# Cross-attention and routed FFN on one core: the first batch's slot list from comparisons and products, a fourth load buffer, the bias row made earlier

## Chip, core and metric

The kernel runs on 1 core of one Trainium2 chip. The metric is the time on the device in microseconds, the median of several runs. The core's engines work side by side, each through its own queue in order: TensorE (PE) for matrix products and turns (transposes by a product with the identity), VectorE (DVE), ScalarE (ACT), GpSimd (POOL), and SyncE (SP), which here only issues transfers. They wait for each other by semaphores.

## What is computed

The reference, cut to what matters (x is 4 x 1024 x 512, the context 4 x 2048 x 512, 8 heads of 64, all float32; the mask is all ones):

```python
x = x + attention(layernorm(x), ctx, mask, Wq, Wkv, Wo)      # softmax(q k^T / 8) v, then @ Wo
z = layernorm(x)
light = gelu(rmsnorm(z) * gamma_l @ w1_l.T + b1_l) @ w2_l.T + b2_l          # 512 -> 256 -> 512, every token
s = z @ routing_token                                                      # 4 x 1024
scores = coor_descent(s, n_iters=50, k=576, eps=1.0)                       # 50 rounds of a logsumexp and a relu
selected_scores, selected_indices = top_k(scores, 512)                     # 512 of 1024 tokens in each batch
routed = take_along_axis(z, selected_indices)
heavy = gelu(rmsnorm(routed) * gamma_h @ w1_h.T + b1_h) @ w2_h.T + b2_h     # 512 -> 2048 -> 512
out = x + light + zeros.at[selected_indices].set(heavy)
```

## The kernel before

All products are made of two parts: each operand is split into a high half (rounded by ACT or POOL, `_hi`) and a low half (the rest, by DVE, `_lo`), and PE adds three of the four products, hi-hi, lo-hi and hi-lo. An operation in the trace on `b_` tiles is the attention, on `c_` tiles the output projection and norm, on `d_` tiles the light FFN and the routing, on `e_` tiles the heavy FFN.

**Attention.** There are 8 passes (`it` = 0 to 7), one for each batch and half of the heads; even passes are first halves. A pass loads six chunks of 512 columns in the order of `ORDER` (line 108): chunks 0, 1, 3 and 5 of the context, chunks 2 and 4 of x. In an even pass chunks 2 and 4 are rows of x, which DVE normalises (`moments` L902, L910, `normalise` L919), PE turns (L1004), ACT copies, and SP stores as xnT; in an odd pass they are read from xnT. `RAW_SLOT` (line 109) names the buffer of each chunk: chunk 1 shares raw_0 with chunks 0 and 4. A chunk's high half is made at L486 (ACT), its low half at L492 (DVE), then PE projects it (L76), four tiles of 12 or 24 products for a context chunk, two for x, into four banks in turn. A bank is free again when DVE has made the low half of what was in it (L536 for k, L540 for v). Then come 16 blocks (`j`) of scores (L1019), softmax, turns (L1039) and weighted values (L1054).

`load_chunk` (SP) waits before each transfer: chunks 2 and 3 for `pv_done` of the whole pass before (raw_1 and raw_2 lie over its probabilities), the others for `x_lo`, the low half of the chunk that had the buffer. Chunk 0 of the next pass is loaded at block 2, chunk 1 in block 15, between the store of that block's reciprocals (r_row, after a wait on `inverted`) and their reading back for all partitions (r_all). After that SP goes through the next pass's two masks, chunk 2, chunk 3, chunk 4.

DVE's queue at the start of an even pass: low half of chunk 1, statistics of chunk 2, low halves of chunk 0's projected tiles, normalising chunk 2.

**Projection and norm** run over 8 chunks of 512 tokens (`c`), four tiles each. SP goes through them with the load of x two chunks ahead and the store of z; at `c == LCHUNKS - 2` it also issues `light.sp`, which is `start_sp`: z of chunk 0 (waits for `o_is_lo` 6), gamma, b1, z of chunk 1 (waits for `o_is_lo` 7), the bias b2 into partitions 0 and 32, two columns of the heavy FFN. In the last chunk PE puts the turns of z's first chunk behind its second and third tile, and ACT and DVE split them (L1257, L1271).

**Light FFN and routing.** For each chunk c: hidden (two tiles of 12 products), turns of chunk c + 1, result of chunk c - 1 (four tiles of 7 products, the first of which is `pick` times `bias_row`, a product that adds b2 in two halves). POOL makes the low half of the hidden values (L1337). The row of b2 is split by ACT (L1428, L1429) and DVE (L1564); PE waits for it (`bias_made` 4) ahead of the first hidden tile. DVE runs the rounds of the routing between its other work: L1485, L1488, L1490 are one round, ten rounds (nine in the last) form a base with an exponent (L1423) at its start and a logarithm (L1436) at its end, both on ACT. After five bases ACT stores the scores (L1445), POOL spreads the first batch's row over all partitions (L1347), and DVE ranks the batch's 1024 tokens, 8 tiles of 128 (L1140, L1143, L1145, sums at L1156 to L1160).

The slot list is the inverse of the ranks: for each of the 512 chosen tokens, in order of rank, its row number and its weight (`pay`). POOL scatters the pairs by rank into DRAM, one indirect transfer for each of 8 tiles (L1166), makes g_lo of the last chunk, waits until all have landed, loads the first 512 pairs back into `slot` (L1357), and gathers the rows of z by them (L1363, four transfers). PE turns the gathered rows (L1827) and the heavy FFN begins.

## Time and profile before

| | us |
|---|---|
| median of 3 runs | 2569.99 |
| lowest and highest | 2565.67, 2571.32 |
| the profiled execution | 2566.34 |
| its span, first to last instruction | 2564.6 |
| PE busy | 2466.4 (96%) |
| DVE busy | 2007.3 (78%) |
| ACT busy | 1752.4 (68%) |
| POOL busy | 719.0 (28%) |

The span splits into the 8 attention passes (to about 1944 us), the projection (to about 2037), light FFN and routing (to about 2175), and the heavy FFN. The mean granted clock of PE is 0.986 of full speed. Times in the rows are from the start of the span. PE overlaps a product's end with the next one's beginning, so the durations of neighbouring rows sum to a little more than the time between their starts; the time between starts is the cost.

### The profile page before, as it was taken

Reading aid. Unit: us, or ns where it says so; the run is one execution under the profiler, and the core shown is the slowest. Engines: PE = TensorE matmul, PEld = TensorE weight load, DVE = VectorE, ACT = ScalarE, POOL = GpSimd, SP = SyncE. Lnnn points to the kernel's source line nnn. Section 1 sums busy time; section 2 is a strip of 40 time slices with the busy share of each in tenths; the row PEclk is TensorE's granted clock in tenths of the full one; section 3 lists DMA queues with packets and bytes.
Section 4 is the critical chain, followed back from the end, with each engine's and each line's share of the span. In section 5 each row is a group of like instructions: output and inputs, shape, how many; then the busy total and the mean of one; then the engine's idle time right before and its main releaser. Section 6 shows DMA issues by size and latency. Waiting matters only on the chain.

```text
span 2564.6 us, 43294 instructions
## 1 busy us (share of the span) xinstructions
PE 2466.4 (96%) x15584; PEld 2194.9 (86%) x15584; DVE 2007.3 (78%) x3842; ACT 1752.4 (68%) x3168; POOL 719.0 (28%) x951
## 2 busy tenths in 40 slices
PE   7999999999999999999999999999999798899997
PEld 6899899889988998899899889988998676688886
DVE  7899799889988997898899889988997695652232
ACT  6788688778877886888588778877886662111110
POOL 1254133304431441144133404331341012330110
PEclk9999999999999999999999999999999899899999
DMA  5123232313232214222231313231227666310100
GB/s 220 44 63 97 100 102 40 110 56 108 40 122 68 57 42 138 82 50 42 99 100 40 109 56 108 41 123 35 55 36 238 216 236 207 125 50 1 50 33 17
DMA packets 119323, 227.97 MB, mean 89 GB/s; under 512 B 33442, under 2 KB 43714, under 8 KB 115012
## 3 DMA queue, kind: packets, MB, share of 16 engines
q1 hardware_dynamic: 98980, 173.73, 22.7%
q0 software_dynamic: 20080, 51.45, 6.6%
q8 instruction: 124, 2.03, 0.4%
q14 instruction: 91, 0.75, 0.2%
q10 hardware_dynamic: 48, 0.02, 0.0%
HBM read 164.14 MB, written 61.00 MB: 88 GB/s over the span
## 4 chain that ended last, share of the span: by engine, by line
PE 85%; DVE 7%; DMA 3%; issue 2%; ACT 2%; POOL 1%; SPq 0%; DVEq 0%; ACTq 0%; POOLq 0%
PE b_ps L1019 18%; PE b_ps L76 17%; PE b_ps L1054 17%; PE b_ps L1039 17%; PE e_ps L76 7%; PE e_ps L1860 7%; DVE b_xs L492 1%; DVE b_probs L864 1%; DVE b_ptlo L877 1%; DMA b_raw<-x 1%; PE d_ps L76 1%; PE b_ps L1004 1%; DMA slots<-pay,place 0%; ACT b_pthi L772 0%; DVE d_least L1485 0%
## 5 line engine op out<-in xcount | busy, mean ns | idle before, releaser
L877 DVE TENSOR_TENSOR b_ptlo<-b_ps,b_pthi 128x512 fp32r<-128x512 f32 x1024 | 658.4, 684 | 101.5 <-ACT b_pthi L772 89.7
L772 ACT ACTIVATE b_pthi<-b_ps 128x512 fp32r<-128x512 f32 x1024 | 594.5, 596 | 147.3 <-PE b_ps L1039 114.3
L1039 PE MATMUL b_ps<-ident,b_probs 128*128 128x128 f32 x4096 | 593.3, 273 | 4.0 <-DVE b_ptlo L877 2.1
L1054 PE MATMUL b_ps<-b_pthi,b_vs 128*128 128x256 f32 x2048 | 589.9, 314 | 6.9 <-DVE b_ptlo L877 6.9
L761 ACT ACTIVATE b_probs<-b_probs,b_lowest 128x1024 f32<-128x1024 f32 x512 | 585.2, 1143 | 4.8 <-DVE b_lowest L864 4.6
L1054 PE MATMUL b_ps<-b_ptlo,b_vs 128*128 128x256 f32 x2048 | 526.3, 282 | 0.0
L1039 PEld LDWEIGHTS b_ps<-ident,b_probs 128*128 128x128 f32 x4096 | 475.2, 140 | 43.1 <-issue 6.9
L1054 PEld LDWEIGHTS b_ps<-b_pthi,b_vs 128*128 128x128 f32 x2048 | 387.5, 189 | 15.1 <-DVE b_ptlo L877 10.1
L1054 PEld LDWEIGHTS b_ps<-b_ptlo,b_vs 128*128 128x128 f32 x2048 | 391.6, 191 | 5.3
L864 DVE CUSTOM_DVE_ANT_0 b_probs<-b_ps,b_mask_add,b_lowest 128x1024 f32<-128x1024 f32 x256 | 327.6, 1280 | 30.6 <-DVE b_lowest L864 28.5
L1019 PE MATMUL b_ps<-b_ks,b_qhi 128*128 128x512 f32 x1024 | 333.3, 407 | 8.2 <-DVE b_lowest L864 8.2
L1019 PE MATMUL b_ps<-b_ks,b_qlo 128*128 128x512 f32 x1024 | 319.0, 392 | 0.0
L727 POOL TENSOR_TENSOR b_o_sum<-b_o_both 64x256 f32<-64x256 f32 x128 | 92.6, 724 | 797.1 <-ACT b_o_both L782 796.4
L864 DVE CUSTOM_DVE_ANT_0 b_probs<-b_ps,b_mask_add 128x1024 f32<-128x1024 f32 x256 | 311.2, 1216 | 0.0
L1738 ACT ACTIVATE e_g<-e_ps,heavy_b 128x512 f32<-128x512 f32 x64 | 44.1, 689 | 301.2 <-PE e_ps L76 301.2
L1019 PEld LDWEIGHTS b_ps<-b_ks,b_qlo 128*128 128x128 f32 x1024 | 192.3, 188 | 44.6
L76 PE MATMUL b_ps<-b_xs,b_whi 128*128 128x512 f32 x768 | 202.6, 398 | 23.4 <-DVE b_ks L536 11.4
L76 PEld LDWEIGHTS b_ps<-b_xs,b_whi 128*128 128x128 f32 x768 | 144.3, 192 | 55.2 <-issue 24.6
L1760 DVE CAST e_g_hi<-e_g 128x512 fp32r<-128x512 f32 x64 | 27.8, 434 | 208.7 <-ACT e_g L1738 208.7
L1019 PEld LDWEIGHTS b_ps<-b_ks,b_qhi 128*128 128x128 f32 x1024 | 166.8, 190 | 28.2 <-DVE b_lowest L864 15.0
L492 DVE TENSOR_TENSOR b_xs<-b_raw,b_xs 128x512 fp32r<-128x512 f32 x196 | 147.9, 806 | 49.9 <-ACT b_xs L486 49.5
L670 POOL TENSOR_SCALAR b_mask_add<-b_mask_in 128x2048 bf16<-128x2048 uint8 x64 | 123.6, 1932 | 197.3 <-DMA b_mask_in<-mask 160.6
(182 smaller groups left out, 3706.0 us busy)
## 6 DMA issues: line engine op xcount, KB each, us to landing
b_raw<-ctxT SPq DMA_DIRECT2D x32, 1024.0 KB, 6.0
b_mask_in<-mask SPq DMA_DIRECT2D x64, 256.0 KB, 4.3
b_whi<-w_split SPq DMA_DIRECT2D x7, 1536.0 KB, 11.6
b_wlo<-w_split SPq DMA_DIRECT2D x7, 1536.0 KB, 15.0
w_split<-b_piece_hi POOLq DMA_DIRECT2D x76, 128.0 KB, 2.6
w_split<-b_piece POOLq DMA_DIRECT2D x76, 128.0 KB, 3.3
b_raw<-x SPq DMA_DIRECT2D x8, 1024.0 KB, 8.0
xnT<-b_raw SPq DMA_DIRECT2D x8, 1024.0 KB, 4.6
```

Of the source, the lines that this page charges most:

```text
L76: ins = pe.matmul(out, w, m, start=(n == 0), stop=last and n == len(pairs) - 1, skip_group_check=True)
L492: last = dve.tensor_tensor(xs[:, c % 2, 1, n], raws[RAW_SLOT[c]][:, n, :], f32(xs[:, c % 2, 0, n]), ALU.subtract)
L670: pool.tensor_scalar(mask_add[:, nb % 2 * NT + nt, :], mask_in[:, nt, :], -1.0, BIG, ALU.add, ALU.mult).then_inc(mask_made, 1)
L727: pool.tensor_tensor(o_sum[:, s, :], o_both[:, s, 0, :], o_both[:, s, 1, :], ALU.add).then_inc(o_summed, 1)
L761: act.activation(piece, piece, ACT.Exp, bias=lowest[:, s, 1:2], scale=-1.0, accum_out=sums[:, s, c:c + 1]).then_inc(exped, 1)
L772: act.activation(pthi[:, g % RING, :], ps[:, TB + g % TBANKS, :], ACT.Copy).then_inc(pt_hi, 1)
L864: dve.tensor_tensor_reduce(out=probs[:, s, c * 1024:(c + 1) * 1024], in0=ps[:, SB + 2 * (k % 2):SB + 2 * (k % 2) + 2, :].rearrange("p a n ...
L877: dve.tensor_tensor(ptlo[:, g % RING, :], ps[:, TB + g % TBANKS, :], f32(pthi[:, g % RING, :]), ALU.subtract).then_inc(pt_lo, 1)
L1019: last = pe.matmul(ps[:, SB + 2 * (k % 2) + m, :], q[:, h, row:row + P], ks[:, h, col:col + CH], start=q is qhi, stop=q is qlo, skip_group ...
L1039: last = pe.transpose(ps[:, TB + g % TBANKS, m * NB + nt * P:m * NB + (nt + 1) * P], probs[:, j % 2 * NT + nt, col:col + P], ident[:, :])
L1054: last = pe.matmul(ps[:, OB, 0:NB], vs[:, 2 * d + m, j % HALF, :], pt[:, v % RING, m * NB:(m + 1) * NB], start=(d == 0 and m == 0 and pt i ...
L1860: last = pe.matmul(ps[:, YB + t, :], gg[:, r, t * P:(t + 1) * P], w2_both[:, m // 2, part, m % 2, :], start=(m == 0 and a == 0), stop=(m = ...
```

## The change

Four things are changed.

1. Attention: chunk 1 gets a buffer of its own, `raw_3`, laid over the first half of `qlo`. Its load waits for all scores of the pass before (in pass 0 for nothing), and is issued ahead of block 15's wait on `inverted`. Chunk 4, in raw_0, waits for the low half of chunk 0 instead of chunk 1.
2. Projection: `light.sp` is issued one chunk sooner, ahead of the store of z of chunk 5.
3. Bias row: ACT's two copies follow its splitting of z's first chunk, DVE's subtraction follows the last tile of the projection, and PE waits for the row ahead of the first result tile.
4. Slot list of batch 0: POOL writes a row of 0 to 511 over `b2_in`; DVE compares it with each tile's ranks (8 comparisons into `z`, one-hot rows) and copies row numbers and weights into `paid_of`; PE adds, for each of four groups of 128 slots, 8 products of the one-hot rows with `paid_of` (two columns); DVE copies the sums into `slot`. The scatters, the waits for them and the load of the slots are gone for batch 0. Batches 1 to 3 keep the way through DRAM.

```diff
-RAW_SLOT = (0, 0, 1, 2, 0, 1)
+RAW_SLOT = (0, 3, 1, 2, 0, 1)
@@ project_out, on_sp
-            if c == LCHUNKS - 2:
+            if c == LCHUNKS - 3:
                 light.sp(sp)
@@ attend_and_project
         qhi = sb("b_qhi", [P, HALF, N], F32R)
+        with ExitStack() as over_qlo:
+            raw_3 = sb("b_raw_3", [P, KT, CH], F32, over_qlo)
         qlo = sb("b_qlo", [P, HALF, N], F32R)
@@ load_chunk
                 if c in (2, 3):
 
                     wait_alone(sp, passed, pv_done, RING + it * G)
+                elif c == 1:
+
+                    if it:
+                        sp.wait_ge(scored, it * QK)
                 else:
 
-                    before = {0: -1, 1: 1, 4: 2, 5: 3}[c]
+                    before = {0: -1, 4: 1, 5: 3}[c]
                     wait_alone(sp, passed, x_lo, 1 + it * CHUNKS + before)
@@ on SP, at each block j
+                    if j == BLOCKS - 1 and it < B * HALVES - 1:
+                        load_chunk(next_b, it + 1, 1)
                     sp.wait_ge(inverted, it * BLOCKS + j + 1)
                     sp.dma_start(r_row[j % 2].rearrange("(p t) -> p t", p=P),
                                  recip[:, j % 2, :]).then_inc(r_out[j % 2], 16)
-                    if j == BLOCKS - 1 and it < B * HALVES - 1:
-                        load_chunk(next_b, it + 1, 1)
@@ light_and_route, start_act
             turned_hi(act, 0, n)
+        act.wait_ge(b2_loaded, 32)
+        act.wait_ge(bias_made, 1)
+        act.activation(bias_row[0:1, :], b2_in[0:1, :], ACT.Copy).then_inc(bias_made, 1)
+        act.activation(bias_row[32:33, :], b2_in[32:33, :], ACT.Copy).then_inc(bias_made, 1)
@@ start_dve
+        if t == 3:
+            dve.wait_ge(b2_loaded, 32)
+            dve.wait_ge(bias_made, 3)
+            dve.tensor_tensor(bias_row[32:33, :], b2_in[32:33, :], f32(bias_row[32:33, :]),
+                              ALU.subtract).then_inc(bias_made, 1)
@@ on_pool
             if c == BASES - 1:
+
                 pool.wait_ge(bias_made, 4)
+                pool.iota(b2_in[:, :].bitcast(I32), pattern=[[1, CHOSEN]], base=0,
+                          channel_multiplier=0).then_inc(ids_ready, 1)
                 pool.wait_ge(row_out, 16)
@@
-        pool.wait_ge(weight_done, 1)
-        pool.wait_ge(ids_ready, 1)
-        pool.wait_ge(placed, 1)
-        scatter_tokens(pool, ranks, slots, 0, scattered)
         hidden_lo(LCHUNKS - 1, 0)
         hidden_lo(LCHUNKS - 1, 1)
-        pool.wait_ge(scattered, 16 * NT_B)
-        pool.dma_start(slot[:, 0:ST, :], slots[0:CHOSEN, :].rearrange("(t p) a -> p t a", p=P)
-                       ).then_inc(slot_loaded, 16)
-
-        pool.wait_ge(turned, (LCHUNKS - 1) * KT)
-        pool.wait_ge(slot_loaded, 16)
+
+        pool.wait_ge(slot_made, 2)
         for t in range(ST):
             pool.indirect_dma_start(out=z[:, 0, t, :], out_offset=None, in_=z_rows,
                                     in_offset=by_token(slot, t)).then_inc(z_first, 16)
@@ on_act
         exponent(0)
-        act.wait_ge(b2_loaded, 32)
-        act.wait_ge(bias_made, 1)
-        act.activation(bias_row[0:1, :], b2_in[0:1, :], ACT.Copy).then_inc(bias_made, 1)
-        act.activation(bias_row[32:33, :], b2_in[32:33, :], ACT.Copy).then_inc(bias_made, 1)
@@ on_dve, routing
             place_tokens(dve, ranks, 0, counted, done, added, 0, placed)
             yield
 
+            dve.wait_ge(turned, LCHUNKS * KT)
+            dve.wait_ge(added, 2)
+            dve.wait_ge(ids_ready, 2)
+            for t in range(NT_B):
+                last = dve.tensor_scalar(z[:, t // TILE, t % TILE, :], b2_in[:, :].bitcast(I32),
+                                         ranks["rank"][:, t:t + 1], None, ALU.is_equal)
+            last.then_inc(matched, 1)
+            dve.tensor_copy(paid_of[:, :, 0], pay[:, 0:NT_B, 0].bitcast(I32)).then_inc(paid, 1)
+            dve.wait_ge(weight_done, 1)
+            dve.tensor_copy(paid_of[:, :, 1], pay[:, 0:NT_B, 1]).then_inc(paid, 1)
+            yield
+
+            dve.wait_ge(slot_found, 1)
+            found = ps[:, TB, 0:2 * ST].rearrange("p (t a) -> p t a", a=2)
+            dve.tensor_copy(slot[:, 0:ST, 0].bitcast(I32), found[:, :, 0]).then_inc(slot_made, 1)
+            dve.tensor_copy(slot[:, 0:ST, 1], found[:, :, 1]).then_inc(slot_made, 1)
+            yield
@@ on_dve, before the chunks
         step()
-        dve.wait_ge(b2_loaded, 32)
-        dve.wait_ge(bias_made, 3)
-        dve.tensor_tensor(bias_row[32:33, :], b2_in[32:33, :], f32(bias_row[32:33, :]),
-                          ALU.subtract).then_inc(bias_made, 1)
@@ on_pe
+        def find_slots():
+
+            pe.wait_ge(z_is_lo, LCHUNKS * KT)
+            pe.wait_ge(matched, 1)
+            pe.wait_ge(paid, 2)
+            for s in range(ST):
+                for t in range(NT_B):
+                    last = pe.matmul(ps[:, TB, 2 * s:2 * s + 2], z[:, t // TILE, t % TILE, s * P:(s + 1) * P],
+                                     paid_of[:, t, :], start=(t == 0), stop=(t == NT_B - 1), skip_group_check=True)
+            last.then_inc(slot_found, 1)
@@ result
+            if c == 0 and t == 0:
+                pe.wait_ge(pick_made, 3)
+                pe.wait_ge(bias_made, 4)
@@
-        pe.wait_ge(pick_made, 3)
-        pe.wait_ge(bias_made, 4)
         for c in range(LCHUNKS):
@@
             result(c - 1, 2)
             result(c - 1, 3)
+        find_slots()
         for t in range(TILE):
             result(LCHUNKS - 1, t)
```

SP at the change from pass 1 to pass 2, before; the names are the buffers with their numbers, ctxT is the context, x the rows of x:

```order
L647 DMA b_r_all<-r_row 64x256 [waits b_o_scaled,b_r_out0]
L640 DMA r_row<-b_recip 128x2 [waits b_inverted]
L568 DMA b_raw_0<-ctxT 128x4x512 [waits b_x_lo]
L647 DMA b_r_all<-r_row 64x256 [waits b_o_scaled,b_r_out1]
L574 DMA b_mask_in<-mask 128x2048 [waits b_mask_made] x2
L568 DMA b_raw_1<-x 128x4x512 [waits b_pv_done]
L568 DMA b_raw_2<-ctxT 128x4x512 [waits b_pv_done]
L568 DMA b_raw_0<-x 128x4x512 [waits b_x_lo]
```

The same place in the changed kernel:

```order
L653 DMA b_r_all<-r_row 64x256 [waits b_o_scaled,b_r_out0]
L574 DMA b_raw_3<-ctxT 128x4x512 [waits b_scored]
L648 DMA r_row<-b_recip 128x2 [waits b_inverted]
L653 DMA b_r_all<-r_row 64x256 [waits b_o_scaled,b_r_out1]
L580 DMA b_mask_in<-mask 128x2048 [waits b_mask_made] x2
L574 DMA b_raw_1<-x 128x4x512 [waits b_pv_done]
L574 DMA b_raw_2<-ctxT 128x4x512 [waits b_pv_done]
L574 DMA b_raw_0<-x 128x4x512 [waits b_x_lo]
```

Chunk 1's load has moved ahead of the last r_row of the pass, into b_raw_3, and no longer waits for b_x_lo.

DVE in the last chunk of the projection, from the third tile (L274) to the negative mean (L280), before:

```order
L274 ISA x,c_total<-b_ps,c_x_in 128x512 [waits c_projected]
L274 ISA c_total 128x1
L1271 SCALAR_TENSOR_TENSOR z_light_lo<-d_ps,d_gamma,z_light_hi 128x512 [waits d_z_is_hi] x2
L274 ISA x,c_total<-b_ps,c_x_in 128x512 [waits c_projected]
L274 ISA c_total 128x1
L280 TENSOR_SCALAR c_neg_mean<-c_total 128x4 [waits c_x1_done]
```

And now:

```order
L274 ISA x,c_total<-b_ps,c_x_in 128x512 [waits c_projected]
L274 ISA c_total 128x1
L1282 SCALAR_TENSOR_TENSOR z_light_lo<-d_ps,d_gamma,z_light_hi 128x512 [waits d_z_is_hi] x2
L274 ISA x,c_total<-b_ps,c_x_in 128x512 [waits c_projected]
L274 ISA c_total 128x1
L1296 TENSOR_TENSOR d_bias_row<-d_b_in,d_bias_row 1x512 [waits d_bias_made,d_b2_loaded]
L280 TENSOR_SCALAR c_neg_mean<-c_total 128x4 [waits c_x1_done]
```

The subtraction of the bias row now stands ahead of the negative mean; before it came after the first step of the routing.

DVE behind the ranks of batch 0 (rank, place), up to the heavy FFN, in the changed kernel; before there are ten additions to x (L1456) in a row behind place, and nothing else:

```order
L1164 TENSOR_TENSOR rank<-rank,counts 128x8 [waits d_added]
L1166 TENSOR_SCALAR place<-rank 128x8 [waits d_added]
L1463 TENSOR_TENSOR x<-d_ps,x 128x512 [waits d_y_done]
L1531 TENSOR_SCALAR z<-d_b_in,rank 128x512 [waits d_ids_ready,d_added,d_turned]
L1531 TENSOR_SCALAR z<-d_b_in,rank 128x512 x7
L1534 CAST d_paid<-pay 128x8
L1536 COPY d_paid<-pay 128x8 [waits d_weight_done]
L1463 TENSOR_TENSOR x<-d_ps,x 128x512 [waits d_y_done] x5
L1541 CAST slot<-d_ps 128x4 [waits d_slot_found]
L1542 COPY slot<-d_ps 128x4
L1463 TENSOR_TENSOR x<-d_ps,x 128x512 [waits d_y_done] x4
```

The comparisons stand between the first and the second of the ten additions, and the copies into slot between the sixth and the seventh, which belongs to the last chunk. On PE the 32 products stand between the four result tiles of chunk 6 and those of chunk 7.

## Rows read from the trace of the kernel before

**Rows 1.** The page, chain that ended last, share of the span by engine.

```profile
PE 85%; DVE 7%; DMA 3%; issue 2%; ACT 2%; POOL 1%; SPq 0%; DVEq 0%; ACTq 0%; POOLq 0%
```

**Rows 2.** List of waits: who waited for whom: us in total, times, longest.

```profile
PE b_ps L76 <- DVE b_ks L536: 11.4, 4, 3.2
```

**Rows 3.** PE timeline, passes 0 and 2: start, us, what, [idle before <-releaser].

```profile
25.87 1.16 PE L76 MATMUL b_ps<-b_xs,b_whi 128*128 128x512 f32 x4 [2.01 <-DVE b_ks L536]
...
493.18 1.16 PE L76 MATMUL b_ps<-b_xs,b_whi 128*128 128x512 f32 x4
...
504.01 0.64 PE L76 MATMUL b_ps<-b_whi,b_xs 128*128 128x256 f32 x4
507.71 1.17 PE L76 MATMUL b_ps<-b_xs,b_whi 128*128 128x512 f32 x4 [3.06 <-DVE b_ks L536]
```

**Rows 4.** DVE timeline, start of pass 2.

```profile
492.23 0.69 DVE L492 TENSOR_TENSOR b_xs<-b_raw,b_xs 128x512 fp32r<-128x512 f32 x1
...
503.25 2.47 DVE L902 BATCH_NORM_STATS2 b_stats<-b_raw 128x6 f32<-128x512 f32 x4 [1.45 <-DMA b_raw<-x]
```

**Rows 5.** Chain in order of time: start, us, what; passes 2, 4 and 6.

```profile
507.71 5.71 PE b_ps L76 x24
...
988.33 8.50 PE b_ps L76 x24
...
1471.87 7.31 PE b_ps L76 x24
```

**Rows 6.** PE timeline, last chunk of the projection and first of the light FFN.

```profile
2027.56 1.13 PE L1295 MATMUL d_ps<-ident,z 128*128 128x128 f32 x8 [2.92 <-DMA z<-z_rows]
2028.40 4.58 PE L76 MATMUL b_ps<-b_xs 128*128 128x512 f32 x12
...
2048.78 2.05 PE L76 MATMUL d_ps<-z_light_hi,light_w_hi 128*128 128x512 f32 x4 [12.19 <-issue]
```

**Rows 7.** DVE timeline, bias row and first round.

```profile
2048.00 0.68 DVE L1564 TENSOR_TENSOR d_bias_row<-d_b_in,d_bias_row 1x512 fp32r<-1x512 f32 x1 [3.58 <-ACT d_bias_row L1429]
2048.71 0.27 DVE L1485 TENSOR_SCALAR_CACHE_REDUCE d_least<-d_e 32x128 f32<-32x128 f32 x1
```

**Rows 8.** ACT timeline, chunk 6 of the norm and first exponent.

```profile
2024.79 2.93 ACT L252 ACTIVATE c_z<-x,c_shift,c_gain 128x512 f32<-128x512 f32 x4 [1.25 <-DVE c_shift L306]
...
2046.42 0.31 ACT L1423 ACTIVATE d_e<-d_above 32x128 f32<-32x128 f32 x1
```

**Rows 9.** DVE timeline, last step of the ranks.

```profile
2154.85 0.17 DVE L1160 TENSOR_SCALAR place<-rank 128x8 int32<-128x8 f32 x1
```

**Rows 10.** POOL timeline, first gather of z.

```profile
2179.17 1.00 POOL L1363 DMA_INDIRECT z<-z_rows,slot  x1 [2.39 <-DMA slot<-slots]
```

**Rows 11.** Chain in order of time, light FFN: eight turns, and the last gather.

```profile
2068.93 0.87 PE d_ps L1295 x8
...
2183.00 5.84 DMA z<-z_rows,slot
```

**Rows 12.** SP timeline, start of pass 2: issues of chunk 1 and of x.

```profile
493.02 0.38 SPq L568 DMA_DIRECT2D b_raw<-ctxT  x1
...
495.17 0.43 SPq L568 DMA_DIRECT2D b_raw<-x  x1
```

**Rows 13.** ACT timeline, start of pass 2: chunk 1's high half.

```profile
498.08 2.20 ACT L486 ACTIVATE b_xs<-b_raw 128x512 fp32r<-128x512 f32 x4 [4.16 <-DMA b_raw<-ctxT]
```

**Rows 14.** SP timeline, last x load of the projection and first load of z.

```profile
2009.08 0.37 SPq L188 DMA_DIRECT2D c_x_in<-x  x1
...
2018.82 0.45 SPq L1240 DMA_DIRECT2D z<-z_rows  x1
```

**Rows 15.** PE timeline: eight turns at the lower clock; end of result(6).

```profile
2148.97 1.97 PE L1295 MATMUL d_ps<-ident,z 128*128 128x128 f32 x8 [2.99 <-DVE z_light_lo L1271]
...
2167.21 0.61 PE L76 MATMUL d_ps<-light_w_lo,d_g_hi 128*128 128x512 f32 x2
```

**Rows 16.** One line's instructions: durations in ns min/median/max, first and last start.

```profile
L919 DVE TENSOR_SCALAR b_raw<-b_raw,b_mv,b_rstd x32: 528/542/2105, 28.6 to 1489.5; 128x512 f32<-128x512 f32 x32
```

More of the change, by code:

```diff
@@ L409, in attend_and_project @@
         mask_add = sb("b_mask_add", [P, 2 * NT, M], BF16)
-        raws = (raw_0, raw_1, raw_2)
+        raws = (raw_0, raw_1, raw_2, raw_3)
         with ExitStack() as later:
@@ L425, in attend_and_project @@
         w_loaded = sem("w_loaded")
-        raw_loaded = [sem(f"raw_loaded{n}") for n in range(3)]
+        raw_loaded = [sem(f"raw_loaded{n}") for n in range(4)]
         x_hi, x_lo = sem("x_hi"), sem("x_lo")
@@ L1187, in light_buffers @@
         ("top1", [cols, 1], F32), ("top", [cols, 1], F32), ("part", [cols, 1], F32), ("level", [cols, 1], F32),
-        ("lg", [cols, 1], F32), ("base", [cols, 2], F32), ("one_minus", [P, cols], F32))}
+        ("lg", [cols, 1], F32), ("base", [cols, 2], F32), ("one_minus", [P, cols], F32), ("paid", [P, NT_B, 2], F32))}
     return g, g_hi, g_lo, {**routing, **small}
@@ L1204, in light_and_route @@
     (flat, above, e, least, pick, bias_row, b2_in, gamma_col, b1_col, chosen, same, apart, spread, own, top1, top,
-     part, level, lg, base, one_minus) = (small[n] for n in (
+     part, level, lg, base, one_minus, paid_of) = (small[n] for n in (
         "flat", "above", "e", "least", "pick", "bias_row", "b2_in", "gamma", "b1", "chosen", "same", "apart",
-        "spread", "own", "top1", "top", "part", "level", "lg", "base", "one_minus"))
+        "spread", "own", "top1", "top", "part", "level", "lg", "base", "one_minus", "paid"))
     sem = lambda name: ctx.enter_context(nc.semaphore("d_" + name))
@@ L1226, in light_and_route @@
     counted, added, placed = (sem(n) for n in ("counted", "added", "placed"))
-    scattered, slot_loaded, z_first = sem("scattered"), sem("slot_loaded"), sem("z_first")
+    z_first = sem("z_first")
+    matched, paid, slot_found, slot_made = (sem(n) for n in ("matched", "paid", "slot_found", "slot_made"))
     out_rows = out.rearrange("b n d -> (b n) d")
@@ L1536, in before_turned @@
             else:
-                ranks_here = 2 if c == BASES + 1 else 0
+                ranks_here = {BASES + 1: 2, LCHUNKS - 1: 1}.get(c, 0)
                 if c == BASES:
@@ L1542, in before_turned @@
                 add_y(c - 2, 3)
-                step(ranks_here)
+                step(0 if c == LCHUNKS - 1 else 1 if c == LCHUNKS else ranks_here)
         def after_turned(c):
```

## The prediction

> **What bounds the kernel now.** I read the chain that ended last first: 85% of the span is TensorE (PE) [rows 1], so an edit pays only where PE stands still on that chain, or where a short dependent chain through the other engines holds it. The list of waits and the PE timeline then give the places. The diff touches three kinds of them.
>
> (a) The start of an attention pass. PE waits four times for VectorE (DVE) on b_ks, 11.4 us in all [rows 2]: 3.06 us at pass 2 (504.65 to 507.71) and 2.0 at the program's start [rows 3], so 6.3 at passes 4 and 6. DVE's own queue is blocked there: its next step is the statistics of the x rows (L902), and x lands at 503.2 [rows 4]. The same 24 products after the wait take 5.71, 8.50 and 7.31 us at the three passes [rows 5]: the longer two ran partly at the lower of the two clocks, after PE had only waited. At passes 1, 3, 5 and 7, where chunk 2 comes from xnT and needs no statistics, this wait is missing: four in all is what the list counts.
>
> (b) The start of the light FFN. PE waits 2.92 us for the load of z, then needs 4.58 us for 12 products (half of 5.71 is 2.9), and later stands 12.19 us with no releaser named [rows 6]. The code names it: `bias_made` reaches 4 only with DVE's subtraction of the bias row, 2048.00 to 2048.68, itself 3.58 us late behind the copies of ScalarE (ACT) [rows 7], which stand after its exponent at 2046.42 [rows 8].
>
> (c) The first batch's slot list. The ranks are ready at 2155.02 [rows 9], the first gather of z is issued at 2179.17 [rows 10], and the last one lands at 2188.84 [rows 11]; only then can the heavy FFN start. That is 33.8 us, of which PE has work for 20.
>
> **Part A, raw_3.** Before, the load of chunk 1 waited for the low halves of chunk 0 (DVE's last begins at 492.23 [rows 4]) and went out at 493.02, with r_all, two masks and x behind it in SP's queue: x at 495.17 [rows 12]. Now it waits for the last scores of the pass only, which are over by then, and it stands ahead of the last `inverted` wait, so it goes out some 8 us sooner. It takes 5.0 us with nothing ahead of it (493.02 to ACT's use of it at 498.08 [rows 12, 13]), and is landed before x is asked for. What holds x next is `pv_done`, PE's last product before its projection at 493.18 [rows 3]: x goes out at about 493.2, 2.0 us sooner, and without 1 MB ahead of it. It takes at most the 8.1 us of now, at least the 5.0 of 1 MB alone; I take 6, nearer the lower end since only two masks are ahead, and it lands at 499.2. DVE then needs 2.9 us for statistics and aggregates and 1.4 for the first two b_ks pieces, so bank 4 is free at 503.5. PE comes to it at 504.65: the whole wait goes, with 1.1 us in hand. Next late would be the normalised x for PE's turn of the rows: DVE is there at about 508, PE at 510.4, covered. Sum: 3.06 + 6.3 = 9.4, and with no wait ahead of them the slow products go too, (8.50 - 5.71) + (7.31 - 5.71) = 4.4. At the program's start chunk 1 no longer waits for chunk 0 either, but the queue is full of other loads: 0 to 2.0, I take 0.5. **A = 14.3.** Lower bound: x keeps its 8.1 us and only leaves 2.0 sooner; then 1.1 of each wait stays, 6 us are won, and with half of the clock 8.
>
> What A adds is 1 MB beside the last block of a pass. r_row, behind it in SP's queue, may land up to a microsecond later, but PE needs nothing of it before the next pass. Zero.
>
> **Part B, light.sp a chunk sooner and the bias row sooner.** The load of z goes out behind the x load of 2009.08 instead of at 2018.82 [rows 14], 9 us sooner, so PE turns it as soon as it is through the second tile, at 2024.6. But ACT is in L252 until 2027.72 [rows 8], and its z_light_hi starts only 0.6 us sooner; what is won is mostly PE's, which runs the third tile beside that. I walk it: third tile done at 2028.3 or a little before; turns 2 and 3 wait for z_light_lo until 2029.9; last tile done at 2033.3 instead of 2036.6. DVE's last x1 follows it, 3.3 us sooner. The subtraction (0.68) now stands behind it and ahead of neg_mean, so the scores are 3.3 - 0.7 = 2.6 sooner; ACT's two copies (1.3) fit where it waits for mean_done. Then the routing rounds: they began at 2048.71, held by the subtraction, while their input e was ready at 2046.73 [rows 7, 8]. Now e alone holds them: 2.0 more. **B = 4.6**, and since all rounds form one serial chain through DVE and ACT down to the ranks, it should arrive undiminished. Bounds: 2.0 (nothing of the z part) and 5.3 (the subtraction costs nothing). PE's 12.19 us do not go with it: PE does its first two hidden tiles in that time, and then waits for z_light_lo of chunk 1 until the first ten rounds are over.
>
> The iota of 128x512 stands on GpSimd (POOL) ahead of its wait for the score row, where POOL has nothing else. Zero, unless it holds DVE for its own length.
>
> **Part C, the slot list.** Removed: eight scatters, their landing, the load of the slots, its landing. Added: on DVE eight comparisons of 128x512 at 0.54 (L919 [rows 16]) = 4.3, and four small copies; on PE 32 plain f32 products with two columns. The comparisons run from the ranks on while PE has the last hidden and result(6) to do, which end 12.8 us after the ranks (2167.82 [rows 15]): covered by 8 us. POOL's g_lo of the last chunk no longer stands behind the scatters. The path is now 12.8 + X + 0.6 for DVE's two copies and the signals + the gather as before (2179.17 to 2188.84 = 9.7) = 23.1 + X, against 33.8: a gain of 10.7 - X.
>
> X, the time of the 32 products, is the term that no row shows: every plain f32 operation of PE in the trace is a turn. Nearest from below: turns of 128x128, eight in 0.87 us [rows 11], 0.11 each, X = 3.5. From above: eight turns in 1.97 us at the lower clock [rows 15], 0.25 each, and four times that if such a product is done in several parts: 1.0 each, X = 32. I take 0.25, X = 8, which is also about one 128x512 product (5.71 / 24 = 0.24). **C = 2.7.** The Trainium skill ("FP8 and Floating Point Precision", TensorE Precision Notes) says that a true FP32 product is 4 passes through the array. By that, with half of a turn's 0.11 us for each pass, an estimate is 0.22 each, X = 7, and C would be 3.7; no run here shows it so far.
>
> The four tiles of result(7) behind the 32 products take 6.6 us and run while the gather does (9.7), so PE is in time for z. Not in the sum, 0 to 2 us each: the gather may be quicker, meeting less of the out and w2 traffic; and PE's pause before the heavy stage shrinks from 14 to about 3 us, so its first products may come at the higher clock.
>
> **Sum.** 14.3 + 4.6 + 2.7 = 21.6. Against the profiled execution (2566.34, of which the span is 2564.6): 2544.7. That execution lies 3.65 under the median of the three runs, 2569.99; against the median it is 2548.4. I name 2547.
>
> **Rivals.**
> 1. *x is slow by itself.* If x takes its 8.1 us without chunk 1 ahead, A is 8 and the time 2553. For it: chunk 3 is asked for 0.5 us behind x and may share the engines with it. Against: chunk 1 had masks and x behind it in the same way and took 5.0. 15%.
> 2. *The 32 products are dear.* X of 14 to 20, 0.45 to 0.6 each: C is -3 to -9, the time 2553 to 2559. 13%.
> 3. *Better than the sum.* X = 4, a quicker gather, a heavy start at the higher clock, 1.5 at the program's start: 2538 to 2541. 8%.
> 4. *Slower than before.* The 32 products again, since they stand alone between ranks and gather with POOL, DVE and result(7) behind them: A + B + 10.7 = 29.6 pays for X up to 29.6, and from X = 35 (1.09 each) the kernel is over 0.2% slower; at 1.2 each it is 2578. 3%.
> 5. *No change.* A and B run into a wait that the walk missed, and X is 10 or more, so that the list gets no shorter; or X is near 30: 2566 to 2572. 4%.
>
> **How the numbers follow.** The forecast (2542 to 2552) has 57%. The range takes in rivals 1 and 3 and most of 2: 2537 to 2560. 0.2% of this kernel is 5 us, about what a measurement can tell from no change. Faster: 57 + 15 + 13 + 8 = 93%; same 4%, slower 3%.
>
> **What would show it.** In the profile after: chunk 1's load ahead of the last r_row of a pass; x asked for right after PE's last product of the pass; no wait on b_ks at passes 2, 4 and 6, and 5.7 us for the 24 products behind it. PE goes from its last projection tile straight into the hidden tiles, and the first d_least comes 4.6 us sooner, measured from the second tile of the last projection chunk. One group of 32 products between result(6) and result(7): its length over 32 settles X; the first gather about 21 us after the ranks. I am wrong if over 1 us of each wait on b_ks stays (A), if the first d_least moves under 2 us against the projection (B), or if the 32 products take over 14 us (C).

## The result, and the profile after

| | before | changed |
|---|---|---|
| median of the runs | 2567.98 us (6 runs) | 2548.43 us (6 runs) |
| profiled execution | 2566.34 | 2549.67 |
| its span | 2564.6 | 2547.9 |
| mean granted clock | 0.986 | 0.990 |

The ratio is 0.9928 (95% interval 0.9913 to 0.9942): 18.5 us faster, 14.9 to 22.3. The forecast was 2547. The total was right; its largest term, part A, was not. The two profiled executions differ by 16.7 us, and three points in time split that along the parts:

| stretch | before | changed | won | forecast |
|---|---|---|---|---|
| A: to PE's first product of pass 7 | 1702.72 | 1694.89 | 7.8 | 14.3 |
| B: from there to the ranks (start of `place`) | 452.13 | 446.98 | 5.2 | 4.6 |
| C: from the ranks to the end | 409.75 | 406.03 | 3.7 | 2.7 |

**Part A.** First PE's and DVE's timelines of the changed kernel at the even passes (in these timelines: start, us, instruction, and in brackets the idle time before it with its releaser). They answer to [rows 3, 4].

```profile
492.82 1.16 PE L76 MATMUL b_ps<-b_xs,b_whi 128*128 128x512 f32 x4
...
505.98 1.16 PE L76 MATMUL b_ps<-b_xs,b_whi 128*128 128x512 f32 x4 [1.70 <-DVE b_ks L538]
...
985.43 2.02 PE L76 MATMUL b_ps<-b_xs,b_whi 128*128 128x512 f32 x4 [1.98 <-DVE b_ks L538]
...
1465.73 1.17 PE L76 MATMUL b_ps<-b_xs,b_whi 128*128 128x512 f32 x4 [1.68 <-DVE b_ks L538]
```

```profile
494.12 2.62 DVE L494 TENSOR_TENSOR b_xs<-b_raw,b_xs 128x512 fp32r<-128x512 f32 x4 [1.55 <-ACT b_xs L488]
501.53 2.47 DVE L908 BATCH_NORM_STATS2 b_stats<-b_raw 128x6 f32<-128x512 f32 x4 [4.80 <-DMA b_raw<-x]
504.45 2.82 DVE L538 TENSOR_TENSOR b_ks<-b_ps,b_ks 64x512 fp32r<-64x512 f32 x4
```

Chunk 1 is no longer late: DVE makes its low halves from 494.12 on, where it began them at 498.75. The wait on b_ks became shorter, and did not go: DVE stands 4.80 us in front of x. SP's timeline says why x is late, against [rows 12]:

```profile
483.80 0.58 SPq L574 DMA_DIRECT2D b_raw<-ctxT  x1
487.71 0.32 SPq L648 DMA_DIRECT2D r_row<-b_recip  x1
492.38 0.45 SPq L653 DMA_DIRECT2D b_r_all<-r_row  x1
492.95 1.54 SPq L580 DMA_DIRECT2D b_mask_in<-mask  x2
494.60 0.38 SPq L574 DMA_DIRECT2D b_raw<-x  x1
```

Chunk 1 went out 9 us sooner (forecast: some 8). But x leaves SP 1.8 us after PE's first product of the pass, behind r_all and the issues of two masks, and then takes 6.9 us. At passes 4 and 6 it is 1.6 and 1.9, then 7.4 and 6.8. The chain of the changed kernel shows the 24 products behind the wait, which answer to [rows 5]:

```profile
505.98 5.71 PE b_ps L76 x24
...
985.43 7.30 PE b_ps L76 x24
...
1465.73 5.73 PE b_ps L76 x24
```

So the waits gave 4.0 us (9.39 before, 5.36 now), the products 2.8 (7.30 and 5.73, where it was 8.50 and 7.31), and the rest, 1.0, is scraps between passes. At the program's start, where the forecast had 0.5, the wait on b_ks fell from 2.01 to 1.25 us, but the products behind it begin 0.16 later, so nothing was won there.

**Part B.** DVE's timeline, against [rows 7]:

```profile
2024.89 0.69 DVE L274 CUSTOM_DVE_ANT_0 x<-b_ps,c_x_in 128x512 f32<-128x512 f32 x1 [1.30 <-PE b_ps L76]
...
2025.62 0.68 DVE L1296 TENSOR_TENSOR d_bias_row<-d_b_in,d_bias_row 1x512 fp32r<-1x512 f32 x1
...
2035.73 0.27 DVE L1492 TENSOR_SCALAR_CACHE_REDUCE d_least<-d_e 32x128 f32<-32x128 f32 x1 [2.33 <-ACT d_e L1434]
```

Before, the last x1 was this one:

```profile
2036.63 0.69 DVE L274 CUSTOM_DVE_ANT_0 x<-b_ps,c_x_in 128x512 f32<-128x512 f32 x1 [1.04 <-PE b_ps L76]
```

The last x1 to the first round took 12.08 us before and takes 10.84 now, with the subtraction inside; the releaser is now the exponent, as forecast. So of the 5.2 us, 3.9 lie ahead of the last x1 (forecast 3.3) and 1.2 between it and the first round (forecast 1.3). From the first round to the ranks it takes 106.1 us in both traces: the gain arrives undiminished.

**Part C.** PE's timeline from the new products to the heavy stage. It answers to [rows 15], and in place of [rows 10, 11] there is POOL's first gather:

```profile
2153.43 11.07 PE L1613 MATMUL d_ps<-d_paid,z 128*128 128x2 f32 x64
2164.36 0.77 PE L76 MATMUL d_ps<-d_bias_row,d_pick 128*128 128x512 f32 x1
...
2173.43 1.04 PE L1861 MATMUL e_ps<-ident,z 128*128 128x128 f32 x8
...
2191.70 0.50 PE L1894 MATMUL e_ps<-w_both,e_g_hi 128*128 128x512 f32 x1 [1.97 <-DVE e_g_lo L1796]
```

```profile
2165.05 1.05 POOL L1374 DMA_INDIRECT z<-z_rows,slot  x1 [15.04 <-DVE slot L1542]
```

The products stand as 64 parts for 32 calls and take X = 10.9 us, not 8. The table of windows shows the clock in them (columns: window, its length, busy time and count of PE, PEld, DVE, ACT, POOL, then granted clock, DMA share, GB/s):

```profile
2153.50:2156.00 2.50, 2.50 (x25) 2.50 (x24) 0.69 (x1) 0.00 (x0) 0.00 (x0) 1.00 0.99 410
2156.00:2158.00 2.00, 2.00 (x13) 2.00 (x12) 0.00 (x0) 0.00 (x0) 0.00 (x0) 0.56 1.00 391
2158.00:2164.50 6.50, 6.50 (x32) 6.50 (x32) 0.00 (x0) 0.00 (x0) 0.00 (x0) 0.50 0.61 212
```

PE is busy without a break, yet the granted clock goes from 1.00 (2.4 GHz) to 0.50 (1.2 GHz) inside the group. A part takes 0.1 us at the higher level and 0.2 at the lower. The group is also followed by slow products: the clock stays at 0.51 until 2170.0, and result(7) takes 9.1 us (2164.36 to 2173.43), where the forecast had 6.6. The first gather is only 1.1 us sooner against the ranks (24.32 before, 23.18 now). Then the other entries come in, which the forecast named and left out of its sum. PE does not stand waiting for z (no idle time at 2173.43, where it had stood 13.74 us), in part because result(7) was slow, and the heavy stage's first 24 products run in 5.6 us where they took 7.4. And a new wait of 1.97 us at 2191.70 gives most of that back. DVE's timeline and SP's show what it is:

```profile
2179.50 0.90 SPq L1702 DMA_DIRECT2D e_rows<-score_row  x2
```

```profile
2187.29 1.28 DVE L1149 TENSOR_SCALAR_CACHE_REDUCE e_junk<-e_rows,sel 128x1024 bf16<-128x1024 f32 x1 [3.80 <-DMA e_rows<-score_row]
```

The row of scores of the second batch landed at 2187.26, and e_g_lo of the second hidden tile stands behind its ranks in DVE's order. Before, the row was asked for at 2189.04, 6.1 us ahead of the stage's first product (2195.18). Now the stage begins 16.6 us sooner (2178.56) and the row's load only 9.5, so it goes out 0.9 us behind that product.

### The profile page after: what moved, and what is told of

Same layout as the page of the kernel before. It is cut to its first block, busy times and chain, and to the rows that moved or that the text cites. A ratio compares the mean times of both kernels' runs of the same rounds, so it can differ in the third digit from the quotient of the medians.

```text
span 2547.9 us, 43417 instructions
## 1 busy us (share of the span) xinstructions
PE 2467.8 (97%) x15648; PEld 2200.5 (86%) x15648; DVE 1993.5 (78%) x3854; ACT 1753.2 (69%) x3168; POOL 708.5 (28%) x943
## 3 DMA queue, kind: packets, MB, share of 16 engines
q1 hardware_dynamic: 98980, 173.73, 22.8%
## 4 chain that ended last, share of the span: by engine, by line
PE 87%; DVE 5%; DMA 2%; ACT 2%; issue 2%; POOL 0%; SPq 0%; DVEq 0%; ACTq 0%; POOLq 0%
PE b_ps L76 18%; PE b_ps L1025 18%; PE b_ps L1060 17%; PE b_ps L1045 17%; PE e_ps L1894 7%; PE e_ps L76 7%; PE d_ps L76 2%; DVE b_probs L870 1%; DMA b_raw<-x 1%; DVE b_ptlo L883 1%; DMA r_row<-b_recip 1%; PE b_ps L1010 1%; DVE b_xs L494 1%; PE d_ps L1613 0%; DVE d_least L1492 0%
## 5 line engine op out<-in xcount | busy, mean ns | idle before, releaser
L1060 PEld LDWEIGHTS b_ps<-b_pthi,b_vs 128*128 128x128 f32 x2048 | 387.4, 189 | 14.9 <-DVE b_ptlo L883 10.2
L1894 PE MATMUL e_ps<-w_both,e_g_hi 128*128 128x512 f32 x512 | 169.3, 392 | 2.0 <-DVE e_g_lo L1796 2.0
## 6 DMA issues: line engine op xcount, KB each, us to landing
b_raw<-x SPq DMA_DIRECT2D x8, 1024.0 KB, 10.2
```

The costliest lines, as they stand in the source:

```text
L1060: last = pe.matmul(ps[:, OB, 0:NB], vs[:, 2 * d + m, j % HALF, :], pt[:, v % RING, m * NB:(m + 1) * NB], start=(d == 0 and m == 0 and pt i ...
L1894: last = pe.matmul(ps[:, YB + t, :], gg[:, r, t * P:(t + 1) * P], w2_both[:, m // 2, part, m % 2, :], start=(m == 0 and a == 0), stop=(m = ...
```

## The experiments

Ratios are against the kernel before, measured beside each. An interval is about 0.0014 either way, 3.5 us, so a difference of two kernels is sure to some 5 us only, and where less is claimed it is read from stretches of the traces.

**a_only: part A alone.** The edit is the diff's first hunk and those on raw_3, `load_chunk` and its place, and nothing of the light stage.

```
-RAW_SLOT = (0, 0, 1, 2, 0, 1)
+RAW_SLOT = (0, 3, 1, 2, 0, 1)
```

> The kernel before with part A alone (raw_3, the load of chunk 1 ahead of the last wait on inverted). The measured trace of the change says 7.8 us up to the start of pass 7, where the forecast had 14.3. If the parts simply add, this kernel is 8 us faster than the one before (ratio 0.997), waits on b_ks at passes 2, 4 and 6 of 1.7 to 2.0 us, x landed 6.7 to 7.4 us after its issue. Rival: the 7.8 us are partly chance of the clock behind each wait (8.50 and 7.31 us before, 7.30 and 5.73 after, for the same 24 products), which would give 5 to 6 us with the products of pass 4 or 6 slow again.

Measured: 2556.55 us, ratio 0.9956 (0.9944 to 0.9969), 9.8 us under the median of before. Waits 1.27, 2.77 and 1.31 us; pass 7 begins at 1692.80, 9.9 us sooner. The waits show that x's load scatters by itself: issued 973.08, it took 7.89 us at pass 4, and 6.84 and 6.29 at the other two. In eight profiled kernels with A and x behind the masks, pass 7 begins between 1691.52 and 1696.43, mean 1693.8: against the one trace of before, A is worth 8.9 us, 6.3 to 11.2. The rival's number is not borne out: A was worth more here, and no stretch of 24 products took over 5.8 us. Its mechanism is: over the eight traces the 24 products at pass 4 took 5.7 us three times, 7.3 four times and 8.6 once, so part of A's scatter is the clock behind the wait.

**a_and_b: the slot list through DRAM again.** The changed kernel with scatters, slot load and waits of the kernel before.

```
+        scatter_tokens(pool, ranks, slots, 0, scattered)
-                 last = dve.tensor_scalar(z[:, t // TILE, t % TILE, :], b2_in[:, :].bitcast(I32),
-        find_slots()
```

> The changed kernel with the slot list through DRAM again, as before (parts A and B only). If C is worth what the two traces show between the ranks and the first gather (1.1 us), plus 1.3 us in the gather and the heavy stage's start at the higher clock, less the wait behind the second batch's ranks, this kernel is 3 to 4 us slower than the changed one and 13 us faster than before (ratio 0.995). Rival: C as forecast, 2.7, all in the list itself, with ranks to first gather 24 us here against 23 there.

Measured: 2554.26 us, ratio 0.9951 (0.9938 to 0.9964). In its trace, pass 7 to ranks takes 447.87 us (454.43 in a_only, without B), ranks to first gather 23.35, ranks to end 408.3. So B holds without C. From the ranks to the end, the three traces with the list through DRAM take 409.8 (before), 407.2 (a_only) and 408.3 us, and four with the products and nothing else changed there 405.2 to 406.0: in the means C is 2.8 us, and 1.1 to 4.6 by single traces. Medians put 6 to 7 us between this kernel and the changed one, with an interval of 5, so they exclude neither theory. The traces are against the rival's "all in the list itself": the first gather goes out 22.7 to 24.3 us after the ranks with the list through DRAM (mean 23.5) and 22.2 to 23.2 with the products (mean 22.8 of five).

**changed_again: the changed kernel once more**, measured beside ranks_later, apart and bf16_together.

> The changed kernel itself, beside the three of this call. It should be 18 to 20 us faster than before, as at first (ratio 0.9928); against the kernel with the list through DRAM (0.9951) that makes C 6 us in medians, where the two profiled executions show 2.2. If it comes nearer 0.994 here, the first 6 us were scatter; the 3.3 us on either side of each interval leave room for both.

Measured: 2547.07 us, ratio 0.9923 (0.991 to 0.9937). The first result holds. Its trace: waits on b_ks of 1.09, 3.01 and 1.05 us at the three passes, pass 7 at 1692.44, pass 7 to ranks 447.70.

**x_first: x ahead of the two masks** in SP's queue.

```
+                if it:
+                    load_chunk(b, it, 2)
                 for nt in range(NT):
                     load_mask(b, it, 0, nt)
-                for c in range(2 if it else 4, CHUNKS):
+                for c in range(3 if it else 4, CHUNKS):
```

> The changed kernel with the load of chunk 2 (x at passes 2, 4, 6) ahead of the two masks in SP's queue. Theory 1 (the late issue and the 0.5 MB of masks ahead make x late): issue about 1.4 us sooner, at PE's first product of the pass, the load 6 us or less, the waits on b_ks gone or under 0.5, 5 us faster than the changed kernel. Theory 2 (x shares the engines with what is asked for right behind it, chunks 3 and 4): issue 1.4 sooner, the load still 7, waits of 0.3 to 0.6 left. Theory 3 (x is slow by itself): the same 7 here and in the next kernel.

Measured: 2542.63 us, ratio 0.9906 (0.9894 to 0.9919), 4 to 6 us faster than the changed kernel. SP and DVE at pass 2:

```profile
492.70 0.38 SPq L574 DMA_DIRECT2D b_raw<-x  x1
493.20 0.91 SPq L580 DMA_DIRECT2D b_mask_in<-mask  x2
494.22 0.49 SPq L574 DMA_DIRECT2D b_raw<-ctxT  x1
```

```profile
499.09 2.47 DVE L910 BATCH_NORM_STATS2 b_stats<-b_raw 128x6 f32<-128x512 f32 x4 [1.96 <-DMA b_raw<-x]
```

x is issued with PE's first product and lands at 499.09; the forecast had said 499.2 for the changed kernel. The waits on b_ks at passes 2, 4 and 6 are gone, and pass 7 begins at 1686.94, 15.8 us sooner than before. All four profiled kernels with this order and chunks 3 and 4 not held begin it between 1686.94 and 1687.39. Theory 1 holds, with a load time at or a little over its bound of 6 (6.4, 5.9 and 6.3).

**x_alone: chunks 3 and 4 held until x has landed.**

```
+                    if c == 3 and of_rows(it, 2):
+                        sp.wait_ge(raw_loaded[RAW_SLOT[2]], 16 * (2 * it + 1))
```

> As the kernel with x first, and chunks 3 and 4 are asked for only when x has landed (masks still behind x). Theory 2 (chunks 3 and 4 share the engines with x): x lands 5 us after its issue, as 1 MB alone did; the waits on b_ks are gone, and chunk 3, 3 to 5 us later, may hold ACT for 0 to 2 us instead. Theory 3 (x is slow by itself): 7 us as in the kernel beside it, and a later chunk 3 makes this one slower than that.

Measured: 2542.76 us, ratio 0.9906. x takes 7.0, 6.2 and 6.7 us, not 5. Theory 2 falls: what is asked for behind x does not slow it. Pass 7 begins 1.9 us later than in x_first, though the medians of the two are alike. What is left is theory 3 in a mild form: 1 MB of x takes 6 to 7 us here whether chunks 3 and 4 stand behind it or not, while one load of 1 MB of ctxT took 5.0 [rows 12, 13]. The masks were behind x in both kernels, so their share was not tried apart.

**ranks_later: the other batches' ranks one hidden tile later.**

```
-            if b == 0 and m < (B - 1) * NT_B // 2:
-                rank_others(m)
+            if b == 0 and 1 <= m < (B - 1) * NT_B // 2 + 1:
+                rank_others(m - 1)
```

> The changed kernel with the ranks of the other batches one hidden tile later in DVE's order (from the second tile of the heavy FFN on, where it was from the first). In the changed kernel PE waits 1.97 us at 2191.70 for e_g_lo, because DVE stands in the ranks whose row of scores landed only at 2187.26. With this order that wait should be gone: the heavy stage 2.0 us shorter, 2 us faster. Rival: the ranks hold the next tile in the same way, and nothing is won.

Measured: 2545.32 us, ratio 0.9915. The wait is gone from the list, and from the first product of the heavy stage to the end it takes 367.1 us, against 369.3 in the changed kernel (369.1 to 369.3 in four traces with the old order): 2.2 won, as the expectation said.

**apart: the 32 products in four groups of 8**, one ahead of each tile of result(6).

```
+            for t in range(TILE):
+                if c == LCHUNKS - 1:
+                    find_slots(t)
...
+                result(c - 1, t)
-        find_slots()
```

> The changed kernel with the 32 products in four groups of 8, one group ahead of each of the four tiles of result(6), and not as one group of 32 behind them. Theory 1 (X is 10.9 us because the clock falls: 25 of the 64 parts in the first 2.5 us, the rest at 0.18 each, the granted clock 1.00 and then 0.50): with products of 512 columns between the groups each group takes 8 x 0.2 = 1.6 us, 6.4 in all, no slow products behind it in result(7) (5.7 us for what took 4 elsewhere), the first gather 4 us sooner, 5 to 6 us faster than the changed kernel. Theory 2 (such a product costs 0.34 whatever the clock): 2.7 us a group, 10.9 in all, 0 to 2 us faster.

Measured: 2552.87 us, ratio 0.9938 (0.9924 to 0.9952), 4 to 6 us slower than the changed kernel. PE:

```profile
2155.96 1.84 PE L1613 MATMUL d_ps<-d_paid,z 128*128 128x2 f32 x16
...
2159.34 1.84 PE L1613 MATMUL d_ps<-d_paid,z 128*128 128x2 f32 x16
...
2176.35 1.97 PE L1862 MATMUL e_ps<-ident,z 128*128 128x128 f32 x8 [7.07 <-DMA z<-z_rows,slot]
```

On the price theory 1 is right: a group of 8 takes 1.7 to 2.0 us, 0.22 a product, 7.1 in all, at a clock of 1.00 for most of it. The clock did fall once, behind the first group: 0.50 from 2149.4 to 2152.3, in products of 512 columns. On the time theory 1 missed, in two places. The last product ended at 2161.05, but DVE's copies into slot stand behind its addition of the last tile of chunk 6 (2162.96), so the first gather went out at 2164.07, 21.9 us after the ranks and not 4 sooner. And PE got z only 12.3 us later, against at most 8.4 and 8.6 in the two traces of the changed kernel, where PE did not wait for it. PE then stood still for 7.07 us and began the heavy stage slow. SP had issued the store of output chunk 6 at 2163.68, 0.4 us ahead of the gather; in the changed kernel it went out 11 us ahead of it (2154.34).

**apart_quiet: the same, that store held until the gather has landed.**

```
             sp.wait_ge(out_done, (c + 1) * TILE)
+            if c == LCHUNKS - 2:
+                sp.wait_ge(z_first, 16 * ST)
```

> The kernel with four groups of 8 products between the tiles of result(6), whose gather took 12.3 us from first issue to PE's turn (8.4 in the changed kernel), with the store of output chunk 6 held until that gather has landed. Theory 1 (the store issued 0.4 us ahead of the gather made it slow): the gather takes 8.4 or less, PE waits 3 us or less where it waited 7.07, and the kernel is 4 us faster than the one with the store free, level with the changed kernel or 1 us better. Theory 2: still 12 us.

Measured: 2558.31 us, ratio 0.9958. The gather took 7.74 us (2164.52 to 2172.26), PE waited 2.55 instead of 7.07, as theory 1 said. What is shown is the store together with what stands behind it in SP's queue: with the store go a load of w2 and the last store, which in apart were issued at 2169.18 and 2170.04, inside the gather's 12.3 us, and here after it. The store alone was not tried. The expected time, level with the changed kernel, was missed by some 9 us: the row of scores came later too (issued 2185.92), and the ranks kept e_g_lo from PE longer:

```profile
2197.99 0.79 PE L1897 MATMUL e_ps<-w_both,e_g_hi 128*128 128x512 f32 x1 [6.35 <-DVE e_g_lo L1799]
```

**bf16_together: one-hot matrix and payload in bf16**, in one group behind result(6).

```
-... ("paid", [P, NT_B, 2], F32))
+... ("paid", [P, NT_B, 6], BF16), ("left", [P, NT_B, 2], F32))
...
-                 last = dve.tensor_scalar(z[:, t // TILE, t % TILE, :], b2_in ...
+                 last = dve.tensor_scalar(z[:, t // TILE, t % TILE, :].bitcast(BF16)[:, 0:D], b2_in ...
```

> The changed kernel with the one-hot matrix and the payload in bf16 (index in two pieces, weight in three, 6 columns), the 32 products in one group behind result(6) as in the changed kernel. If the cost is that of the parts (64 of them in f32) and of the clock together, 32 parts at 0.10 or less take 2 to 3.2 us and end before the clock falls: X 3, the first gather 7 us sooner less 0.6 for three more small steps of DVE, 6 to 8 us faster than the changed kernel. If the number of parts is not what counts, X stays 8 or more and the time within 3 us of the changed kernel.

Measured: 2543.65 us, ratio 0.9907 (0.9892 to 0.9922), 3 to 5 us faster than the changed kernel, short of the 6 to 8 expected. PE:

```profile
2150.24 0.95 PE L1628 MATMUL d_ps<-d_paid,z 128*128 128x6 bf16 x32
...
2162.39 1.97 PE L1876 MATMUL e_ps<-ident,z 128*128 128x128 f32 x8 [4.69 <-DMA z<-z_rows,slot]
2165.15 1.97 PE L1876 MATMUL e_ps<-ident,z 128*128 128x128 f32 x8 [0.79 <-DVE z_heavy_lo L1795]
2168.68 2.08 PE L76 MATMUL e_ps<-z_heavy_hi,w_hi 128*128 128x512 f32 x4 [1.56 <-DVE z_heavy_lo L1795]
```

X is 0.95 us, 0.03 each, and the first gather goes out 13.6 us after the ranks, where it took 22.3 to 23.2 in two traces of the changed kernel. Of these 9 us about 3 arrive (ranks to end 402.9 us, where it was 405.2 and 406.0). The gather again follows the store of chunk 6 by 1 us and takes 10.2; PE waits 4.69 for it and begins at the lower clock (its first 24 products 7.9 us); and e_g_lo is waited for 3.13 us.

**all_three: x_first, bf16_together and ranks_later in one.**

> The changed kernel with the three edits that won alone: x ahead of the masks (5 us in medians), the bf16 products in one group behind result(6) (3.4), the ranks of the other batches one tile later (1.8 in medians; the wait of 3.13 us for e_g_lo that the bf16 kernel had). If they add: 2547 - 5 - 3.4 - 3.1 = 2535 to 2536, ratio 0.987 to 0.988. Rival: what one edit wins in the heavy stage's start another gives back (PE waits for the gather 4.7 us, then its first products run slow), 2537 to 2539.

Measured: 2537.09 us, ratio 0.9885 (0.9869 to 0.99), inside the rival's range: the three do not quite add. The wait of 4.5 us for the gather and the slow start are still there.

**early: products ahead of tile 2 of result(6), store of chunk 6 held, the ranks two tiles later.** The rest is as in all_three; DVE's copies into slot also move ahead of its addition of that tile.

```
+            if c == LCHUNKS - 1:
+                find_slots()
             result(c - 1, 2)
```

> As the kernel with all three, with the products ahead of tile 2 of result(6), DVE's copies of the slots ahead of its addition of that tile, the ranks of the other batches two tiles later instead of one, and the store of output chunk 6 held until the gather of z has landed. Theory 1 (a gather that shares the engines with a store of 1 MB takes 10 to 12 us from first issue to PE's first turn, alone 8 or less): the gather goes out 3 us sooner, takes 7.5 to 8 and lands about when PE ends result(7); no gap of 4.7 us ahead of the heavy stage, its 24 first products in 5.7 us and not 7.5; 5 to 7 us faster than the kernel with all three. Theory 2 (the length of the gather does not hang on the store): still 10 us, and the store held back makes w2 and the row of scores late: no gain or a loss of 1 to 3 us.

**early_open: the same with the store not held.**

> As the kernel beside it, with the store of chunk 6 not held. Theory 1: the store goes out within 2 us of the gather as in the bf16 kernel, and the gather takes 10 us or more, lands 2 to 3 us later, PE waits for it 2 to 3 us and starts slow; 3 to 5 us slower than the kernel with the store held. Theory 2: the same gather, and 0 to 2 us faster than that kernel.

Measured: 2534.15 us (ratio 0.9873, 0.9858 to 0.9888) and 2537.03 us (0.9884). First PE's row of early, then that of early_open:

```profile
2153.65 1.09 PE L1881 MATMUL e_ps<-ident,z 128*128 128x128 f32 x8 [1.40 <-DMA z<-z_rows,slot]
```

```profile
2157.50 1.97 PE L1879 MATMUL e_ps<-ident,z 128*128 128x128 f32 x8 [2.27 <-DMA z<-z_rows,slot]
```

From first issue to PE's first turn the gather took 10.1 us with the store held and 10.9 without. That is far from the 7.5 to 8 that theory 1 wanted for a quiet gather. Held, it still had a load of w2 beside it (1 MB, issued 2145.77, 2.2 us after the gather's first). That this load was the cause was not tried, and x_first speaks against it as a rule: there such a load went out 1.7 us ahead of the gather, and PE had z after at most 8.7 us. From the ranks to the first product of the heavy stage it is 25.0 against 27.5 us: the hold is worth 2.5, made of a first gather 0.6 sooner after the ranks, a gather 0.9 shorter, and turns that start at the higher clock (5.2 us from the first turn to the first product, not 6.3). The medians differ by 2.9, just under the 3 to 5 that theory 1 expected. But early's gain over all_three is 3 us in medians, not 5 to 7. Two things took the rest. Early's first 24 products still ran mostly at 1.2 GHz, and with the ranks two tiles later the second batch's gather came 1.88 us late for PE at 2218.23. Early beats both kernels: 32.5 us under the one before.

## Why the prediction was right, point by point

- **A, 14.3 forecast, 7.8 in the trace and 8.9 over eight traces. This step failed.** Right: chunk 1 lands long before x is asked for, and the whole wait and the slow products behind it hang on x. Wrong: that x "goes out at about 493.2", and "I take 6". The masks were counted as bytes ahead of x and not as issues; with r_all's late issue they cost 1.6 to 1.9 us of SP's time. The load was 6.8 to 7.4. The two make x 2.6 to 3.0 us later than forecast, and only 1.1 was in hand: 1.7 to 2.0 of each wait stayed, and with them slow products at pass 4 (7.30 us for 24, where 5.71 was forecast). x_first shows it from the other side: same buffers, masks moved, and the term is 15.8. This is rival 1 in size (8), but only in part in cause: ahead of the masks x takes 6 to 7 us and not 8.1, and over half of what was missing (1.6 to 1.9 of 2.6 to 3.0) was its late issue.
- **B, 4.6 forecast, 5.2 in the trace.** From pass 7 to the ranks twelve traces with B take 446.7 to 448.9 us (mean 447.8), and the two without it 452.1 and 454.4: in the means B is 5.5. Each step is there: z asked for at 2000.96, last x1 sooner, e as the releaser of the first round.
- **C, 2.7 forecast, 3.7 in the trace, 2.8 in the means of four traces and three. The total was right, but not its working.** The term that was mis-sized is X: 10.9 us, not 8, since the clock fell inside the group. So the first gather went out 1.1 us sooner after the ranks, and 0.7 in the means, where the sum had 2.7. It would have been less still, had result(6) not ended 11.6 us after the start of place, where it was 13.0 before. At the higher clock a product is 0.22 us, close to the 0.25 taken from the turns. The Trainium skill ("FP8 and Floating Point Precision", TensorE Precision Notes) gives a true FP32 product 4 passes. The trace shows 2 parts a product, each of 0.1 us or more, so it neither shows the passes nor refutes them; the estimate by that page, 7 us, is what apart measured at the higher clock. What the sum left out, a gather in use 8.4 us after its first issue instead of 9.7 and the faster start of the heavy stage, paid for it, less the new wait of 1.97, which no rival named. That two errors cancelled here is luck.
- **The total.** 21.6 forecast; 16.7 between the profiled executions, and medians 19.6 and 20.6 us apart. The distance of 1.4 between 2548.4 and 2547 is smaller than it deserves to be. The sum was 4.9 us too large. That 2547 was named and not the sum's 2544.7 took back 2.3 of it, and that the changed kernel's median lies 1.2 under its profiled execution took back 1.2 more.

## What to carry to other kernels

A load's arrival is its place in the queue plus its length: count each issue ahead of it, small ones too, and whatever the queue waits for. A short wait of TensorE costs more than itself when the work behind it runs at 1.2 GHz (8.50 us for 24 products behind the 3.14 us wait at pass 4, where they take 5.7 at the higher clock), so here removing the wait wholly won more, and more evenly, than halving it: pass 7 began within 0.5 us in four traces, against 4.9 in eight. When a transfer is moved forward, look up which store or load it now meets: in apart 4 us won on PE came back as 4 us of a slower gather.

## What the runs showed of the hardware that was not expected

- TensorE's granted clock fell from 2.4 to 1.2 GHz while it was busy without a pause on 64 parts of products of 2 columns, in all five traces that have this group (after, changed_again, x_first, x_alone, ranks_later). In four groups of 8, with products of 512 columns between, it was 1.00 in three groups and 0.86 in one in apart, but 0.50 between the first two, and 1.00 in all four groups in apart_quiet.
- 32 plain f32 products with a 128x128 stationary matrix and 2 columns took 7.1 us in apart, mostly at the higher clock, and 10.9 in one group; 32 in bf16 with 6 columns took 0.95.
- A gather of four times 128 rows took 7.7 us from first issue to use with nothing else issued on SP's queue from 10.5 us before it until it had landed (apart_quiet). In seven kernels in which a store of 1 MB was issued between 1.3 us before it and 3.1 us after it, it took 8.6 to 12.3. The store's place alone does not give the length: 0.1 us ahead it was 8.6 (a_only), 0.4 ahead 12.3 (apart), 1.0 to 1.3 ahead 9.5 to 10.2. Beside a load of 1 MB issued 2.2 us behind it (early) it took 10.1. Why it varies so stays open.
